# Attention stage: ScalarE takes a slot's exponentials ahead of its copies

## What was changed

In a slot, ScalarE's list begins with the three exponentials, whatever else lies in the slot. Before, that was so only in the slot after the experts (`batch_at(n, 1)`); in the slots with queries and keys of batches 1 and 2 they came behind the copies of turned probabilities, and in all other slots behind these and the copies of scores. Nothing else is changed; the work of every engine is the same.

```diff
                     def window(n):
-                        if batch_at(n, 1):
-                            exps(*divmod(n, NP))
+                        exps(*divmod(n, NP))
                         if n >= 2:
                             copy_turned(*divmod(n - 2, NP))
                         qkv = batch_at(n, 2)
                         if qkv in (1, 2):
-                            exps(*divmod(n, NP))
                             copy_qk(qkv)
                         for m in scores_at(n):
                             copy_scores(*divmod(m, NP))
-                        if qkv not in (1, 2) and not batch_at(n, 1):
-                            exps(*divmod(n, NP))
                         if qkv and qkv > 2:
                             copy_qk(qkv)
```

## What the kernel has to compute

```python
eo = gelu(einsum('ebsh,eho->ebso', gelu(einsum('bsd,edh->ebsh', x, w1) + b1), w2) + b2)
h = h + einsum('ebso,be->bso', eo, g)          # g: the two chosen experts of each batch
Q, K, V = split((layernorm(h) @ W_qkv.T).reshape(...).transpose(...))
S = einsum('bhqd,bhkd->bhqk', Q, K) / sqrt(hd)
A = softmax(S)
vals, idx = top_k(A, 32)                        # 32 of 192 keys are kept in each row
tkA = zeros_like(A).at[bi, hi, qi, idx].set(vals)
h = h + (einsum('bhqk,bhkd->bhqd', tkA, V) -> (B, N, E)) @ W_o.T
```

## Baseline

| | before |
|---|---|
| median of 3 runs | 733.74 us (732.69 to 739.03) |
| the profiled execution's own time | 737.34 us |
| its span | 735.5 us |
| PE / DVE / ACT / POOL busy | 519.4 / 470.0 / 378.7 / 178.6 us |
| first and last mask of the attention | 380.3 and 643.2 us from the start |

### Its profile

How to read it: one execution, slowest core, us unless ns; L and a number is a source line. 1 busy time by engine, 2 the same in 40 slices (tenths; PEclk the granted TensorE clock), 3 DMA queues, 4 the chain that set the end, 5 groups by cost and what they waited for, 6 DMA issues and landing times. The chain is left out here.

```text
span 735.5 us, 17593 instructions
## 1 busy us (share of the span) xinstructions
PE 519.4 (71%) x4737; PEld 414.0 (56%) x4738; DVE 470.0 (64%) x2415; ACT 378.7 (51%) x1627; POOL 178.6 (24%) x347
## 2 busy tenths in 40 slices
PE   7667666666676666774686888787869786650896
PEld 4555555555555555551554666665656554540796
DVE  5455555555555555545087878989999899921342
ACT  6555455454554545544445656657565664420463
POOL 5200000000000000000006345364555454416143
PEclk9555555555555555557657757779786775655798
DMA  4740000000000000000301101011020000002231
GB/s 151 270 126 0 0 0 0 0 0 0 0 0 0 0 0 0 0 0 0 116 1 59 59 0 60 1 59 35 25 59 2 0 2 1 2 0 86 72 92 44
DMA packets 14624, 24.31 MB, mean 33 GB/s; under 512 B 3392, under 2 KB 8640, under 8 KB 14448
## 3 DMA queue, kind: packets, MB, share of 16 engines
q1 hardware_dynamic: 12976, 20.95, 9.1%
q0 software_dynamic: 1184, 2.83, 1.1%
q10 hardware_dynamic: 416, 0.01, 0.0%
HBM read 18.45 MB, written 5.32 MB: 32 GB/s over the span
## 5 line engine op out<-in xcount | busy, mean ns | idle before, releaser
L589 PE MATMUL bank<-h,wh 128*128 128x8 f16 x2304 | 93.3, 171 | 94.8 <-DVE h L543 94.2
L589 PEld LDWEIGHTS bank<-h,wh 128*128 128x128 f16 x2304 | 76.6, 105 | 114.8 <-DVE h L543 114.2
L132 PE MATMUL bank<-xn_in,wi 128*128 (+1 forms) x392 | 119.4, 398 | 0.7 <-DVE xn_in L380 0.7
L562 ACT ACTIVATE sig_ig<-bank 128x16 f32<-128x16 f32 x192 | 35.5, 185 | 133.8 <-PE bank L589 133.8
L534 DVE SCALAR_TENSOR_TENSOR cell<-sig_ig 128x8 f32<-128x8 f32 x192 | 32.4, 169 | 103.7 <-ACT sig_ig L562 103.7
L132 PEld LDWEIGHTS bank<-xn_in,wi 128*128 128x128 f32 x392 | 97.8, 309 | 1.1 <-issue 1.0
L1257 DVE MATCH_REPLACE8 rest<-m,rest 128x192 f32<-128x192 f32 x288 | 95.6, 341 | 0.0
L1252 DVE MAX8 m<-rest 128x8 f32<-128x192 f32 x288 | 83.5, 344 | 0.0
L674 POOL MEMSET ones<- 8x128 f32 x1 | 0.2, 194 | 297.9 <-POOLq L487 297.9
L1319 POOL TENSOR_TENSOR prob<-keep,ex 128x192 f32<-128x192 f32 x96 | 55.3, 590 | 25.7 <-DVE keep L1269 21.4
L543 DVE TENSOR_TENSOR_SCAN h<-mul,add 128x40 f16<-128x40 f32 x192 | 46.5, 242 | 18.8 <-ACT add L577 0.7
(11 more groups left out here) (241 smaller groups left out, 1084.6 us busy)
## 6 DMA issues: line engine op xcount, KB each, us to landing
ew<-expert SPq DMA_DIRECT2D x16, 258.0 KB, 2.9
xw<-expert SPq DMA_DIRECT2D x1, 4112.0 KB, 14.5
ew<-expert SPq DMA_DIRECT2D x16, 256.5 KB, 3.5
scr_x<-blank SPq DMA_DIRECT2D x1, 2441.5 KB, 20.4
xs<-scr_x SPq DMA_DIRECT2D x19, 128.5 KB, 2.0
tw<-tokw SPq DMA_DIRECT2D x1, 512.0 KB, 3.8
x_sb<-xT SPq DMA_DIRECT2D x1, 512.0 KB, 5.5
h_in<-txtT SPq DMA_DIRECT2D x1, 512.0 KB, 6.7
```

The costliest lines, as they stand in the source:

```text
L132: pe.matmul(o, wi[:, j * P:(j + 1) * P], xn_in[:, cols], start=(j != 2), stop=False, skip_group_check=True)
L589: mm = pe.matmul(gate_out(j, k, q * B, (q + 1) * B), wh[w][:, j * P:(j + 1) * P], h16[:, :, part], start=False, stop=False, skip_group_che ...
```

## A guess before measuring

The prediction took the chain between ScalarE and TensorE to bound the attention, with VectorE waiting on it. It summed 733.7 - 1.9 + 0.5 = 732.3 us and predicted 732 us, 8 times in 10 between 725 and 737.

## Measured

Change in run time: -0.97%.

| | before | changed |
|---|---|---|
| median | 733.16 us, 11 runs (731.7 to 739.4) | 730.84 us, 11 runs (721.6 to 732.4) |
| ratio of the times | | 0.9903, 95% interval 0.9874 to 0.9932 |
| profiled execution / span | 737.34 / 735.5 us | 721.59 / 719.7 us |
| first / last mask | 380.3 / 643.2 us | 378.8 / 627.7 us |

A gain of 1.0% by the ratio. Both kernels scatter: the changed one lies at 721.6 to 723.2 us in three runs, at 726.5 in two, and at 730.8 to 732.4 in six. So the median says less than the ratio: the medians are 2.3 us apart, the means (734.6 and 728.1 us) 6.5, and the ratio gives 7. All ratios leave out the few runs that were over 1.5% above the fastest of their kernel. In a second series its ratio was 0.9894 (0.9837 to 0.9951).

A forecast was written before the change was run, and what follows sets the result against it.

The forecast's parts named there:

- 1.9 us won: Last wait, slot 24's mask: could be released at 590.3 us instead of near 592.2, so 1.9 us come off.
- 0.5 us lost: ScalarE-TensorE chain: later queries and some tenths per later slot with values, against earlier table loads; 0.5 us lost in all.
- VectorE's waits are the mark of a slower chain between ScalarE and TensorE: Attention masks: VectorE's 24.2 us of waits in 12 masks come from exponentials running late for want of their turn.
- the wait behind the Gelu block stays: First of two waits per set of experts: already served with exponentials first, so the change does not remove it.
- the waits two slots behind the experts give nothing of their own but the last: Second waits go, but the next Gelu block takes earlier ones back; only slot 24's brings 1.9 us.
- two waits for each set of experts: VectorE's masks in the attention: one wait behind the Gelu block, a second two slots behind the experts.
- the chain pays for later queries: Slots 2 and 5: turned copy moves behind the exponentials, so TensorE's weighing and queries start up to 1.4 us later.
- each later slot with values lose some tenths: Later slots with values: each loses some tenths of a us on the chain, part of the 0.5 us lost.
- The way that was named for the other side: Ahead of every Gelu block: exponentials fill ScalarE's idle time, half of 24.2 us goes, 721.6 us; faster by over 1%: 0.20.

## Looking back

### Why the prediction was right in direction and why the gain was larger

The prediction was 732 us, no change beyond 1%, made of 1.9 us won and 0.5 us lost. Measured was a ratio of 0.9903 (0.9874 to 0.9932), about 7 us, with a median of 730.84 us against 733.16. The time fits, but partly by luck, for both terms were too small and of opposite sign. In a trace of the changed kernel of 731.5 us, the later slots (from slot 7's mask to the last) were 10.6 us shorter than in the trace before, where 1.9 us were counted on, and the early ones (from the first mask to slot 7's) 5.3 us longer, where the whole loss was put at 0.5 us. In the trace of 721.6 us the early ones were not longer but 2.9 us shorter.

The main cause of the gain: in attention slots 8 to 31 VectorE, the engine that sets the pace there, no longer waits for exponentials. Before, it did so 10.3 us in seven slots from 8 to 24; in two traces of the changed kernel, 0 and 0.55 us. From slot 7's mask to the last then took 182.9 and 183.3 us instead of 193.9 us. With the new order in slots 8 to 31 alone the ratio was 0.9867 (0.9817 to 0.9916), with the new order in slots 0 to 7 alone 0.9967 (0.9924 to 1.0011), and there 6.9 us of the later waits were left although the granted clock from 450 to 650 us was no lower (0.77, against 0.75 and 0.76).

**That VectorE's waits are the mark of a slower chain between ScalarE and TensorE** (TensorE's products and ScalarE's copies of them, each waiting for the other) was right. Before, ScalarE's longest waits from 450 to 600 us ended on TensorE, 9.1, 7.3 and 7.2 us in total, and none on GpSimd's biases, though these come from VectorE in every slot. The Trainium skill, in "Perfetto Trace Analysis", section "Optimization Strategy", says to find the gaps on the engine one optimises and then what releases them; here the gaps of VectorE named the exponentials, 24.2 us in 12 waits, and the spans of the two kernels differ by 15.8 us, of which the gaps make 12.8.

**That the wait behind the Gelu block stays** failed, and with it the sum: of the waits from slot 8 on, only the last one was counted, 1.9 us. (The Gelu block is the ten Gelu of a batch's experts on ScalarE, between two table loads; VectorE waits for the exponentials of the slot behind it.) The prediction took the chain as given and asked only what comes earlier within it. But in a slot with experts the three exponentials were a link of it: in slot 10, ScalarE first waited 1.72 us for the turned probabilities, then copied, took exponentials from 471.00 us and began the table load at 472.43 us. Now they fill the idle time, and the table load follows the last copy of scores within 0.1 us. With the new order in these seven slots alone the kernel won 0.5% (0.9947, 0.9917 to 0.9978), and the waits that stood behind the Gelu blocks of slots 10 and 22 (1.91 and 1.95 us) were gone, though that behind slot 6's rose from 1.80 to 5.68 us. The table load itself still takes 1.28 us in all traces. The Trainium skill ("ScalarE: Activation LUTs", "What ACT_TABLE_LOAD costs") gives about 1283 ns for the load and about 1380 ns of drain with it, 2.66 us in all. The trace agrees on the load, at 1283 ns in each of the seven before Gelu, and shows no drain: in slot 10 before, the load began 0.02 us behind the exponentials and Gelu 0.01 us behind the load, so 1.28 us is the figure here.

**That the waits two slots behind the experts give nothing of their own but the last** was right for the gain alone. Taken away without the others (the new order in all slots but those of the experts), the kernel won 0.2%, which can't be told from none (0.9983, 0.9953 to 1.0013), and 4.4 us of waits stood behind the last two Gelu blocks, 2.5 us of them where there had been none. Left alone (the new order in the slots of the experts only), they make 7.9 us in five slots, where they had been 6.5 us. So VectorE loses part of the time at whichever wait comes next. That both together bring more than the sum is likely from this, but the ratios don't show it: 0.9947 times 0.9983 is 0.9930, within the interval of the whole. The reading behind this step was also too regular. It had two waits for each set of experts, but the experts in slots 14 and 18 had one each, and for those in slots 0 and 3 the second came three slots behind, not two.

**That the chain pays for later queries** was right, and its size, 0.5 us, probably too small. In slots 2 and 5, where ScalarE's exponentials now delay TensorE's queries, its idle time ahead of the copy of queries rose from 2.01 to 3.31 us, in slot 2 as in slot 5. Without the new order in slots 2 and 5 the ratio was 0.9861 (0.9811 to 0.9910) against 0.9894 (0.9837 to 0.9951), and at mean clocks of 0.633 to 0.639 it took 723.3 and 726.1 us against 731.1 and 731.5. So the cost is likely some us in most runs, but with four runs each it isn't settled. The prediction also had each later slot with values lose some tenths; ScalarE's idle time ahead of the later queries did rise (4.7 to 11.5 us from 450 to 600 us), but nothing of it reached VectorE. From slot 8 on, with four slots between them, ScalarE has slack: there it waits for biases, 12.0 us from 450 to 600 us in the run of 721.6 us and 6.4 us in one of 731.5 us (none before), and VectorE all but never for exponentials.

**The way that was named for the other side**, the chain shortened by exponentials in idle time ahead of each Gelu block, 721.6 us, given a chance of 0.20 as faster by over 1%, was the mechanism that acted. Its time was met only in the shortest runs (721.6 to 723.2 us in three of eleven). Half of the 24.2 us does go in such a run; in one of 731.5 us it was 4.6 us, as the first batches waited longer, 19.1 us instead of 11.4.

What stays open is why some runs have the longer waits in slots 1 to 7. The one traced had the lower granted clock there (0.61 against 0.78 from 405 to 435 us), and matmuls take longer at it, but no run held the clock while all else stayed. A longer wait also changes TensorE's own idle time, so cause and effect were not parted.

### What to carry to other kernels

When a busy engine waits for a helper, look at what the helper does around its own idle time: work whose inputs have long been there belongs ahead of the copy that it would wait for, not behind it. Don't count several waits of the busy engine on one slower chain as separate gains: with one kind removed, part of the time can come back at the next. A sign that the chain has become as fast as the engine is that the helper begins to wait for the engine. Where such a chain holds small matmuls, compare runs of like granted clock, or by ratio over a dozen runs; two traces alone overstated this gain twofold.

### What the hardware showed that was not expected

TensorE's granted clock was not the same from run to run of one program, and the time went with it: eleven runs of the changed kernel went from 0.634 and 732.4 us to 0.660 and 721.6 us. Within the attention it moved between 0.50 (1.2 GHz) and 1.00 (2.4 GHz) over a few microseconds: in the trace before it was 1.00 from 411 to 420 us, and after TensorE had idled 1.66 us for a copy, up to 419.5 us, it was 0.56 from 420.2 to 422.7 us, with another 0.70 us of idle time in between, and 0.50 from there to 426 us. The two levels fit the Trainium skill, "TensorE: Matmul & The Clock Gate", section "What's actually happening", which has the clock either at half or at full rate. In slot 5, one matmul of 32 x 192 scores took 0.68 us at 0.50 before:

```profile
429.62 0.68 PE L976 MATMUL bank<-kt,qt 32*128 32x192 f32 x1 [0.58 <-ACT kt L1131]
```

and 0.42 us at 1.00 in the changed kernel:

```profile
425.64 0.42 PE L976 MATMUL bank<-kt,qt 32*128 32x192 f32 x1 [0.58 <-ACT kt L1131]
```

So the same slot can cost the chain more or less with the same work in it.
